# A written table of every engine's order in a fused kernel of two attentions and an expert layer

## The chip, the cores and the metric

The kernel runs on one core of one Trainium2 chip. The metric is the device time of one execution, in microseconds (us). It stands for eight batch entries, each taken through both layers.

## The reference

Eight inputs x[512, 256] pass through two layers, each an attention with a residual followed by a small mixture of experts with a residual and a layer norm. Cut to what is computed (names as in the text below):

```python
# layer A: local attention, 16 heads of 16, over 44 fixed offsets
idx = t - offsets                      # 0..40, 96, 128, 384
scores = (q[t] . (k[idx] * (1 + scale_embed))) / 4 + pos_bias
out = softmax(scores, valid only) @ v[idx];  x = x + out @ w_out
# layer B: causal attention, 16 heads of 16, full softmax
x = x + softmax(mask(Q @ K.T / 4)) @ V @ Wo + bo
# behind each of the two: experts (F)
cont = sigmoid(ln(x) @ enc_W + enc_b) @ s2c_W + s2c_b
gates = top-2 of softmax(tanh(cont @ rW1 + rb1) @ rW2 + rb2), renormalised
moe = sum over 8 experts of gate * (relu(cont @ We1 + be1) @ We2 + be2)
x = x + layernorm(sigmoid(sigmoid(moe @ c2s_W + c2s_b) @ dec_W + dec_b))
```

Each attention works on the layer-normed x. The softmax over the offsets keeps the invalid ones out.

## The kernel before, in words

The work is cut into calls. A call A0 to A7 is the local attention of one batch entry, B0 to B7 the causal one, F0 to F14 an expert layer on all 512 rows, and the last expert layer is split by rows into G0 and H0. The attention calls run in the order A0, A1, B0, A2, B1, A3, ..., A7, B6, B7; expert call F(n) belongs to the n-th of them. Setup work (S0) prepares weights.

A call is a list of phases, and a phase has one block on each engine that it needs. `local_phases()` (line 151), `causal_phases()` (line 209) and `expert_phases()` (line 281) list them, each block with a length in us and with the blocks that it needs. The phases that the text speaks of:

- every call: `stats` and `xn` (VectorE: moments, and the normalised rows), between them `pow` (GpSimd: the power -1/2, line 1112), `turn` (TensorE transposes xn; ScalarE copies the high part, VectorE the rest).
- A: `qk` and `v` (projections, 6 and 12 matmuls in parts), `prod` 0 to 23 (VectorE multiplies q with shifted k, line 1495, in one of four buffers of which the first six use two; TensorE sums them over the head with 32-column matmuls, line 1817), `sT` (ScalarE reads the sums), `tS` 0 to 3 (TensorE transposes scores back; VectorE subtracts the maximum), `p` (ScalarE exp), `write` and `read` (SP: through a band in DRAM, lines 1003 and 1015), `pA` (four per tile) and `pB` (two per tile) (TensorE transposes of the band; pA is copied by ScalarE, pB by VectorE, line 1508), `far` (GpSimd), `oT` (TensorE: weights times values, line 1857), `on`, `oNT`, `pr` (back to rows, normalise, output projection, and its addition to x on VectorE).
- B: `qk`, `v`, `mid` and `lo` (parts of q and k), `out` and `stack` (SP: through DRAM), `S` (h, n) (raw scores of head h, read by VectorE for their maximum, line 1546), `mx`, `mT` (the maxima), `ST` (scores again, with the maximum; ScalarE exp, line 1261), `PV` (times values, line 1924), `oT`, `on`, `oNT`, `pr`.
- F, G, H: `enc`, `cont`, `rh`, `lg`, `hid` 0 to 15, `gexp`, `gates`, `gT`, `gb` 0 to 3, `eo` 0 to 3 (line 2004), `c2s` 0 to 3, `dec` 0 to 3 (line 2017, read by ScalarE at 1318), `stat_2`, `stats_2`, `pow_2`, `close` (VectorE: eight operations, lines 1658 and 1663), `ln_b`.

`ordered()` (line 553) makes one sequence of phases for each engine before the program is built, and `play()` (line 665) issues them in that sequence; an engine runs its instructions strictly in order and waits at each for its semaphores. In the kernel before, `ordered()` is a list scheduler: over all lines of phases (`LINES`, `line_of`: phases of one line keep their order on an engine) it repeatedly takes the one that could start first by the lengths, in steps of `TICK`, and among equals that with the least value of `urgency`:

```python
return PULL.get((u.stage, engine), {}).get(kind, 0) + CALL_PULL[u.stage][u.nth] - DEPTH * rank[x]
```

It also deals out PSUM. There are eight banks; each fill (`fills_of`, line 505) takes the bank that by these times comes free first, and a TensorE phase waits for the read of the previous fill of its bank. `tiled` (line 547) says which TensorE phases use 32 columns (prod, PV, eo, and oT of A); a change between the two kinds is counted with `LOAD`, 0.1 us.

Of the kernel before, what the change touches and what calls it, by code (L numbers as in the profile page):

```python
# [10 lines left out]
KD = D // P  # L11
# [197 lines left out]
def causal_phases():  # L209
# [17 lines left out]
    def raw(h, n):  # L227
        p.put(("S", h, n), ("PE", (0.2, 0.25, 0.1)[n], ("stack", h // 4, "DMA")), ("DVE", (0.64, 0.76, 0.38)[n]))
# [52 lines left out]
def expert_phases(u):  # L281
# [66 lines left out]
def calls():  # L348
# [7 lines left out]
    for n, (s, b) in enumerate(attention):  # L356
# [15 lines left out]
PULL = {
    ("A", "ACT"): {"turn": -3740, "qk": 3450, "v": 7757, "sT": -22585, "p": 13945, "pA": 3082, "oT": 96},
    ("A", "DVE"): {"stats": 140, "xn": 2038, "turn": 2193, "prod": 35768, "tS": 114, "far_den": 5983, "on": 506, "pB":
        -5782},
    ("A", "PE"): {"turn": -113, "qk": -2033, "prod": -4258, "v": 631, "tS": 4572, "pA": 40058, "oT": -843, "on":
        -3957, "pB": -4279, "oNT": -1418, "pr": 17255},
    ("B", "ACT"): {"turn": -5547, "qk": 8234, "v": 4, "mid": 52473, "mT": -1384, "ST": -6937, "oNT": -662},
    ("B", "DVE"): {"xn": 3983, "turn": -7085, "qk": 7430, "lo": 39969, "S": 25692, "mx": -12749, "on": -44209, "pr":
        -19135},  # L380
    ("B", "PE"): {"turn": 1730, "qk": 698, "v": 18127, "S": 16062, "mT": -18702, "ST": 508, "PV": -18360, "on": 3000,
        "oNT": -9107, "pr": -36358},
    ("F", "ACT"): {"turn": 987, "enc": 11802, "rh": -15332, "gexp": -30393, "gT": 139, "gb": -5, "c2s": -436, "dec":
        -3660},
    ("F", "DVE"): {"stats": -834, "turn": -9252, "cont": -7533, "lg": 123, "gates": 13, "ln_b": 36405, "eo": 2081,
        "stat_2": 4374, "stats_2": 158, "close": 1024},
    ("F", "PE"): {"turn": -4264, "enc": -56, "cont": -6069, "rh": -2313, "lg": -1789, "hid": 614, "gT": 549, "gb":
        398, "eo": 6748, "c2s": 97, "dec": 28381},
    ("G", "ACT"): {"turn": 18, "enc": -4058, "hid": 8310, "gexp": -40073, "gT": 4276, "gb": -9624, "c2s": 2438, "dec":
        -6296},  # L390
    ("G", "DVE"): {"xn": 6177, "turn": -2826, "cont": 2128, "lg": -3648, "gates": -3938, "ln_b": 772, "eo": -1686,
        "stat_2": -1352, "stats_2": 2754, "close": 1107},
    ("G", "PE"): {"turn": 4056, "enc": -589, "rh": -1479, "lg": -5887, "hid": 833, "gT": -10537, "c2s": 2443, "dec":
        -5041},
    ("H", "ACT"): {"turn": -4999, "enc": 12534, "cont": -5593, "rh": 3682, "hid": 3563, "gexp": 369, "gT": -23, "gb":
        2745, "c2s": 9098, "dec": 2772},
    ("H", "DVE"): {"stats": 5091, "xn": -6925, "turn": 6486, "lg": 2574, "gates": 10217, "ln_b": -881, "eo": 589,
        "stat_2": 3881, "stats_2": -1711, "close": -1578},
    ("H", "PE"): {"turn": -556, "enc": -989, "cont": 68, "rh": -3401, "lg": -1167, "hid": 54485, "gb": 2610, "eo":
        3106, "c2s": 1768, "dec": -725},  # L400
    ("setup", "ACT"): {"qkv_w": -15380, "tables": -1580, "scaled": 2439, "rounded": 426, "ready": 6274},
    ("setup", "DVE"): {"qkv_w": -13016, "slots": 40, "split": 2565, "biases": -1469},
    ("setup", "PE"): {"slots_pe": -33, "tables_pe": -16970, "sums": 3953, "ready_pe": -6774},
}
# [148 lines left out]
def ordered():  # L553
# [34 lines left out]
    for x in blocks:
        if x not in rank:
            ranked(x)  # L590

    def urgency(x):

        u, name, engine = x
        kind = name[0] if isinstance(name, tuple) else name
# [1524 lines left out]
```

How the kernel before makes its waits and increments, by code:

```python
        @block.sync  # L970
# [10 lines left out]
            load_weights("A", SETUP_W, qkv_loaded)  # L981
            sp.dma_start(kept[:, 0:A_W], kept_dram[:, 0:A_W]).then_inc(pack_a_loaded, 16)
            sp.dma_start(setup_only[:, 0:S_W], setup_dram[:, 0:S_W]).then_inc(pack_s_loaded, 16)
            sp.dma_start(setup_only[:, S_W:SETUP_W], setup_dram[:, S_W:SETUP_W]).then_inc(pack_b_loaded, 16)
            sp.dma_start(kept[:, A_W:KEPT_W], kept_dram[:, A_W:KEPT_W]).then_inc(pack_b_loaded, 16)
            load_weights("F", SETUP_W + 2 * QKV_W, pack_b_loaded)
            load_weights("B", SETUP_W + QKV_W, pack_b_loaded)
            load_x(1)
            load_x(2)
            sp.wait_ge(setup_pool, 1)
            w = (BW + 1) * H // 8
            for i in range(TT):
                sp.dma_start(band_dram[i, :].rearrange("(t r w) -> t r w", t=P, r=8),
                             kT[:, 0:w].unsqueeze(1).broadcast_to([P, 8, w])).then_inc(setup_band, 16)
            sp.wait_ge(pack_a_loaded, 16)
            def write_band(u, k):
                sp.wait_ge(*SETTLED)
                sp.wait_ge(*nth(u, "pa_ready", k + 1))
                dst = band_dram[k, :].rearrange("(t r) -> t r", t=P)[:, 0:NEAR * H]
                sp.dma_start(dst, p_nat[:, k % 2, 0:NEAR, :].rearrange("p j h -> p (j h)")
                             ).then_inc(sem["A"]["band_written" + PARITY[k % 2]], 16)
# [104 lines left out]
            def power(u, norm, which=""):  # L1109
                pool.wait_ge(*nth(u, "var" + which, 1))
                rows = rows_in(u)
```

## Time and profile before

| | us |
|---|---|
| median of 3 runs | 1700.02 |
| lowest and highest | 1699.19, 1702.94 |
| the profiled execution, its time | 1698.63 |
| its span, first to last instruction | 1696.5 |
| TensorE matmuls busy in the span | 1540.2 |
| VectorE busy | 1264.5 |
| ScalarE busy | 815.3 |
| GpSimd busy | 157.5 |

The profile is of one execution. PE is TensorE's matmuls, PEld its weight loads (beside the matmuls), DVE is VectorE, ACT ScalarE, POOL GpSimd, SP SyncE (it issues the DMAs). An engine's idle time is what lies between its instructions, and the profile names for each such wait the instruction whose semaphore ended it. "L1817" is line 1817 of the kernel. Most instructions have operands named by the buffer they lie in: arena_AB holds nearly all buffers of both attentions, arena_F those of the experts, bank is PSUM.

### The profile page before, as it was taken

Reading aid. Unit: us, or ns where it says so; the run is one execution under the profiler, and the core shown is the slowest. Engines: PE = TensorE matmul, PEld = TensorE weight load, DVE = VectorE, ACT = ScalarE, POOL = GpSimd, SP = SyncE. Lnnn points to the kernel's source line nnn. Section 1 sums busy time; section 2 is a strip of 40 time slices with the busy share of each in tenths; the row PEclk is TensorE's granted clock in tenths of the full one; section 3 lists DMA queues with packets and bytes.
Section 4 is the critical chain, followed back from the end, with each engine's and each line's share of the span. In section 5 each row is a group of like instructions: output and inputs, shape, how many; then the busy total and the mean of one; then the engine's idle time right before and its main releaser. Section 6 shows DMA issues by size and latency. Waiting matters only on the chain.

```text
span 1696.5 us, 29589 instructions
## 1 busy us (share of the span) xinstructions
PE 1540.2 (91%) x11156; PEld 948.2 (56%) x11171; DVE 1264.5 (75%) x3077; ACT 815.3 (48%) x1546; POOL 157.5 (9%) x160
## 2 busy tenths in 40 slices
PE   5589889998999989999899998999999999898988
PEld 3174575456744566544665557545674456556556
DVE  6959766996578957799578975699657895755834
ACT  4043445526364454536455263552636445364545
POOL 1010110100101010020200101010010111000000
PEclk9899999999999999999999999999999999899999
DMA  9040360006400163002610055000640015305000
GB/s 323 26 163 15 118 196 2 12 6 226 112 2 16 41 221 76 3 15 95 203 43 3 15 188 150 2 5 13 215 123 2 16 55 195 78 2 150 3 14 14
DMA packets 50715, 133.93 MB, mean 79 GB/s; under 512 B 6320, under 2 KB 22640, under 8 KB 46096
## 3 DMA queue, kind: packets, MB, share of 16 engines
q1 hardware_dynamic: 50576, 132.03, 24.4%
q8 instruction: 92, 1.51, 0.4%
q14 instruction: 47, 0.39, 0.1%
HBM read 80.86 MB, written 46.04 MB: 75 GB/s over the span
## 4 chain that ended last, share of the span: by engine, by line
PE 58%; DVE 30%; ACT 4%; POOL 4%; issue 3%; DMA 0%; DVEq 0%; POOLq 0%; ACTq 0%
PE bank L1728 24%; DVE arena_AB L1495 12%; PE bank L2017 7%; PE bank L2004 5%; PE bank L1817 4%; POOL rstd_F L1112 3%; PE bank L1837 3%; PE bank L1889 3%; DVE bank L1546 3%; PE bank L1754 2%; PE bank L1924 2%; PE bank L1857 2%; PE bank L1901 2%; POOL rstd_AB L1112 1%; DVE arena_AB L1447 1%
## 5 line engine op out<-in xcount | busy, mean ns | idle before, releaser
L1495 DVE TENSOR_TENSOR arena_AB<-qT,kT 128x2048 f32<-128x2048 f32 (+3 forms) x240 | 399.7, 1714 | 10.6 <-ACT kT L1189 6.5
L1546 DVE CUSTOM_DVE_ANT_0 bank<-bank,causal_b 128x512 f32<-128x512 f32 (+3 forms) x512 | 233.6, 523 | 71.1 <-PE bank L1889 70.2
L1817 PE MATMUL bank<-arena_AB,slot_w 128*32 128x512 f32 x1408 | 196.4, 613 | 46.1 <-DVE arena_AB L1495 46.0
L1261 ACT ACTIVATE arena_AB<-bank 128x512 f32<-128x512 f32 (+1 forms) x352 | 169.1, 588 | 95.7 <-PE bank L1905 95.1
L1296 ACT ACTIVATE arena_F<-bank,kept 128x512 f32<-128x512 f32 (+1 forms) x256 | 156.2, 682 | 14.4 <-PE bank L1728 12.2
L1112 POOL TENSOR_TENSOR rstd_F<-var_eps_F,minus_half 128x4 f32<-128x4 f32 (+1 forms) x34 | 58.7, 1727 | 987.0 <-DVE var_eps_F L1411 987.0
L1728 PE MATMUL bank<-cont_hi,by_cont 128*128 128x512 f32 (+3 forms) x289 | 119.1, 416 | 7.9 <-DVE arena_AB L1546 7.0
L2017 PE MATMUL bank<-kept,arena_F 128*128 128x256 f32 x512 | 121.0, 381 | 2.2 <-ACT arena_F L1313 1.3
L1728 PE MATMUL bank<-arena_F,kept 128*128 128x512 f32 (+1 forms) x272 | 117.1, 573 | 1.2 <-DVE arena_F L1645 1.2
L1817 PEld LDWEIGHTS bank<-arena_AB,slot_w 128*32 128x32 f32 x1408 | 37.3, 109 | 140.3 <-DVE arena_AB L1495 82.8
L2004 PE MATMUL bank<-arena_F,kept 128*64 128x512 f32 (+1 forms) x512 | 115.1, 586 | 0.2 <-ACT arena_F L1296 0.2
L1728 PE MATMUL bank<-cont_lo,by_cont 128*128 128x512 f32 (+3 forms) x289 | 109.1, 382 | 0.0
L1901 PE MATMUL bank<-arena_AB 99*128 99x256 bf16 (+3 forms) x512 | 104.6, 301 | 0.2
L2017 PEld LDWEIGHTS bank<-kept,arena_F 128*128 128x128 f32 x512 | 92.6, 189 | 19.4 <-issue 2.0
L1924 PE MATMUL bank<-arena_AB,V_b 128*32 128x512 f32 (+3 forms) x1024 | 89.2, 440 | 4.5 <-ACT arena_AB L1261 3.7
L1889 PE MATMUL bank<-arena_AB 96*128 96x512 bf16 (+3 forms) x512 | 89.3, 306 | 1.1 <-DMA arena_AB<-ones_b 0.4
L1213 ACT COPY arena_AB<-bank 128x512 f32<-128x512 f32 x128 | 69.0, 593 | 36.8 <-PE bank L1837 36.3
L1905 PE MATMUL bank<-causal_T,ident_b 128*128 128x128 bf16 (+2 forms) x352 | 85.9, 244 | 0.0
L1400 DVE BATCH_NORM_STATS2 stats_F<-arena_F 128x6 f32<-128x256 f32 x62 | 26.2, 424 | 79.6 <-ACT arena_F L1318 79.5
L1901 PEld LDWEIGHTS bank<-arena_AB 99*128 99x128 bf16 x512 | 44.0, 98 | 69.8 <-issue 45.3
L1202 ACT ACTIVATE arena_AB<-bank,kept 128x512 f32<-128x512 f32 (+1 forms) x48 | 33.5, 697 | 102.9 <-PE bank L1824 102.7
L1640 DVE SCALAR_TENSOR_TENSOR arena_F<-bank,kept,arena_F 128x512 f32<-128x512 f32 (+1 forms) x68 | 48.4, 717 | 41.0 <-ACT arena_F L1309 29.7
(243 smaller groups left out, 2775.0 us busy)
## 6 DMA issues: line engine op xcount, KB each, us to landing
arena_AB<-band SPq DMA_DIRECT2D x32, 1344.0 KB, 6.9
arena_AB<-stacks SPq DMA_DIRECT2D x64, 384.0 KB
stacks<-qT SPq DMA_DIRECT2D x48, 256.0 KB, 2.8
band<-arena_AB SPq DMA_DIRECT2D x32, 328.0 KB, 5.3
stacks<-xnT SPq DMA_DIRECT2D x32, 256.0 KB, 2.6
band<-kT SPq DMA_DIRECT2D x4, 1352.0 KB, 20.1
stacks<-xn SPq DMA_DIRECT2D x16, 256.0 KB, 6.9
v<-V SPq DMA_DIRECT2D x8, 306.0 KB
```

Source lines behind the costliest of these rows:

```text
L1112: nc.gpsimd.tensor_tensor(norm.rstd[:, rows], norm.var[:, rows], minus_half[:, rows], ALU.pow).then_inc(sem[u.stage]["rstd" + which], 1)
L1261: nc.scalar.activation(p_T[n % RS][:, cols[0]:cols[-1] + 1, 0:w], ps[:, 0:len(cols) * w].rearrange("p (c q) -> p c q", c=len(cols)), ACT.E ...
L1296: nc.scalar.activation(hid_of(u)[:, n % RH, cols], ps[:, 0:w], ACT.Relu, bias=c("be1", n, 1)).then_inc(read, 1)
L1495: ins = nc.vector.tensor_tensor(prod[SET_AT[i]][:, col:col + c, :], qT[:, hf, :].unsqueeze(1).broadcast_to([P, c, T]), k, ALU.mult)
L1546: ins = nc.vector.tensor_tensor_reduce(out=s, in0=s, in1=causal[:, (TT - 1 - i) * P:T], scale=-1.0, scalar=BIG, op0=ALU.add, op1=ALU.min, ...
L1728: ins = nc.tensor.matmul(out(ps), w, x, start=n == 0, stop=n == len(pairs) - 1)
L1817: ins = nc.tensor.matmul(ps[HS * col:HS * (col + 1), :], slot_w[:, slot(n), :], prod[SET_AT[i]][:, col, :], start=r == 0, stop=False, skip ...
L1889: ins = nc.tensor.matmul(ps[:, at:at + (i + 1) * P], stacks[0:K, h // 4, 0, h % 4, i * P:(i + 1) * P], stacks[0:K, h // 4, 1, h % 4, 0:(i ...
L1901: nc.tensor.matmul(ps[:, at * w:(at + 1) * w], stacks[0:K + 3, g, 1, col, k * P:(k + 1) * P], stacks[0:K + 3, g, 0, col, k * P:T], start=a ...
L1924: ins = nc.tensor.matmul(ps_o[HS * col:HS * (col + 1), k * P:T], V_b[:, k, columns_of(4 * g + col)], p_T[n % RS][:, col, 0:w], start=k == ...
L2004: ins = nc.tensor.matmul(ps[M * e:M * (e + 1), 0:width], we2[:, 2 * n + e, k, :], hid_of(u)[:, (4 * n + 2 * e + k) % RH, cols], start=k == ...
L2017: ins = nc.tensor.matmul(ps[:, 0:D], t_moe[:, k, n * P:(n + 1) * P], dec_w[:, k, :], start=k == 0, stop=False)
```

## The change

`ordered()` no longer searches. The sequence of each engine stands in a table, `ORDERS`. A token such as `A3.1x4` means: the next four phases of line 1 of call A3. The tables `PULL`, `CALL_PULL`, `TICK`, `DEPTH` and `CLOCK` are gone, and so are `ranked` and `urgency`. What is left of `ordered()` plays the table against the lengths to find the bank of each fill. The lengths are changed too. No phase, instruction, operand or buffer is added or removed.

```diff
@@ lengths
-    p.put("pow", ("POOL", 1.0, ("stats", "DVE")))
+    p.put("pow", ("POOL", 1.3, ("stats", "DVE")))
...
-        p.put(("pr", i), ("PE", 0.78 if far else 0.89, ("oNT", i, "ACT")), ("DVE", 0.36))
+        p.put(("pr", i), ("PE", 0.87 if far else 0.98, ("oNT", i, "ACT")), ("DVE", 0.36))
...
-        p.put(("qk", m), ("PE", 1.29, *turned), ("ACT", 0.48))
+        p.put(("qk", m), ("PE", 1.4, *turned), ("ACT", 0.48))
...
-            p.put(("eo", n), ("PE", us(1.87, 0.15), *needs),
+            p.put(("eo", n), ("PE", us(1.79, 0.05), *needs),
...
@@ orders
-LOAD, CLOCK = 0.1, 1.0
-TICK, DEPTH = 0.02, 12.72
-PULL = {
...
-}
+LOAD = 0.1
+ORDERS = {
+    "DVE":
...
+    "SP":
...
+ }
@@ def ordered():
-    followers = {x: [] for x in blocks}
...
-    first = {x: urgency(x) for x in blocks}
...
+    order, lanes = {}, {}
+    for e, text in ORDERS.items():
+        lanes[e] = []
+        at = {line: 0 for line in queues[e]}
+        for token in text.split():
+            line, _, number = token.partition("x")
+            call, _, which = line.partition(".")
+            u = CALL_OF[call]
+            for _ in range(int(number or 1)):
+                lanes[e].append(queues[e][u, int(which)][at[u, int(which)]])
+                at[u, int(which)] += 1
+        order[e] = [x[0:2] for x in lanes[e]]
...
+    def advance(e):
...
+            for fill, (_, n) in zip(names, banks):
+                reader_of[n] = (x[0], x[1], reader) if isinstance(reader, str) else (x[0], *reader)
+                fills[x[0], fill] = (n, used[n])
                 used[n] += 1
```

Spelled out for call A3, from the last product to oT1, the TensorE sequence of the kernel before and of the table (four phases in a row are shortened to their range):

```
before: prod23 F4.rh F4.hid0-3 F4.lg F4.hid4-7 tS0 tS1 tS2 F4.eo0 eo1 hid8-9 gT0 hid10-12 gb0-3
        hid13-15 eo2 eo3 tS3 pA0,0-2 F4.c2s0-3 pA0,3 F4.dec0-3 oT0 pA1,0-2 on0 pA1,3 pB1,0-1 oT1
table:  prod23 F4.rh F4.hid0-4 F4.lg F4.hid5-7 eo0 eo1 gT0 hid8-10 gb0 gb1 hid11-13 gb2 hid14-15
        gb3 eo2 eo3 tS0 tS1 F4.c2s0-3 tS2 tS3 F4.dec0-3 pA0,0-3 oT0 pA1,0-3 pB1,0-1 on0 oT1
```

Behind oT3 of A3, on TensorE:

```
before: oNT2 oT3 pr2 on3 A4.turn0-1 oNT3 pr3 A4.qk...
table:  oT3 oNT2 on3 pr1 pr2 oNT3 pr3 A4.turn0-1 B2.S0,0 ...
```

On VectorE, from the last raw score of B1 to the products of A3 and the normalised rows of F4, and SP's sequence for A3:

```
before: S15,2 mx1 prod1 F3.stat_2,0 prod2 stat_2,1-3 stats_2 prod3 close prod4 B2.stats prod5 B2.xn
        prod6-9 B1.on0-1 prod10 on2 pr0 prod11 on3 pr1 prod12 pr2-3 B2.turn0-1 F4.stats prod13 F4.xn
table:  S15,2 F3.stat_2,0-2 mx1 stat_2,3 stats_2 prod0 close B2.stats prod1 prod2 B2.xn prod3-8
        B1.on0-1 prod9 on2-3 prod10-11 B2.turn0-1 pr0-3 prod12 F4.stats prod13 F4.xn
SP before: B2.out0 write0 B2.out1 read0 write1 read1 B2.out2 write2 write3 read2 read3
SP table:  B2.out0 B2.out1 B2.out2 write0 write1 read0 read1 write2 write3 read2 F4.store read3
```

At the start, on TensorE and on VectorE:

```
before: A0.qk0 qk2 qk1 qk3 v0 v1 prod0 prod1 ...   | xn qkv_w slots turn0 turn1 prod0 ...
table:  A0.qk0 qk2 qk1 qk3 prod0 prod1 v0 prod2 ... | xn qkv_w turn0 turn1 slots prod0 ...
```

The calls A2, A4 and A6 have the same shape as A3 behind eo3; A5 keeps tS0 to tS2 before eo3.

## Rows read from the trace of the kernel before

**Rows 1.** The page: span, and busy time of each engine.

```profile
span 1696.5 us, 29589 instructions
PE 1540.2 (91%) x11156; PEld 948.2 (56%) x11171; DVE 1264.5 (75%) x3077; ACT 815.3 (48%) x1546; POOL 157.5 (9%) x160
```

**Rows 2.** Busy time by stage: stretch, its length, engines, granted clock, DMA share, GB/s.

```profile
0.00:130.00 130.00, 85.53 (x738) 51.99 (x738) 96.25 (x138) 43.10 (x73) 15.65 (x28) 0.93 0.50 167
130.00:317.00 187.00, 172.41 (x1216) 104.99 (x1218) 146.60 (x355) 87.53 (x158) 16.07 (x17) 0.97 0.23 75
317.00:1325.00 1008.00, 945.56 (x6894) 581.88 (x6900) 779.10 (x1890) 495.52 (x930) 100.00 (x90) 0.99 0.24 75
...
1325.00:1696.50 371.50, 336.68 (x2324) 209.32 (x2317) 242.56 (x698) 189.12 (x385) 25.73 (x25) 0.96 0.19 60
```

**Rows 3.** The page: the chain that ended last, by engine.

```profile
PE 58%; DVE 30%; ACT 4%; POOL 4%; issue 3%; DMA 0%; DVEq 0%; POOLq 0%; ACTq 0%
```

**Rows 4.** TensorE's waits from 317 to 1325: total us, times, longest us.

```profile
PE bank L1817 <- DVE arena_AB L1495: 20.7, 25, 1.6
PE bank L1857 <- DVE arena_AB L1508: 17.4, 12, 3.1
PE bank L1736 <- DVE xn L1433: 7.1, 5, 1.6
```

**Rows 5.** VectorE in order of time: start, length, operation, idle time before it.

```profile
622.79 1.67 DVE L1663 SCALAR_TENSOR_TENSOR x_second<-arena_F,rstd_F,x_second 128x256 f32<-128x256 f32 x4
624.50 0.88 DVE L1508 COPY arena_AB<-bank 40x320 f32<-40x320 f32 x2
```

**Rows 6.** TensorE in order of time, 608 to 634.

```profile
610.84 1.97 PE L2017 MATMUL bank<-kept,arena_F 128*128 128x256 f32 x8 [0.59 <-ACT arena_F L1313]
...
618.39 1.08 PE L1857 MATMUL bank<-arena_AB,V 128*32 128x128 f32 x32
619.40 1.62 PE L1837 MATMUL bank<-kept,arena_AB 128*128 128x128 f32 x12
...
625.70 1.94 PE L1857 MATMUL bank<-arena_AB,V 128*32 128x128 f32 x32 [3.08 <-DVE arena_AB L1508]
```

**Rows 7.** Busy time by stretch, columns as in rows 2.

```profile
624.00:632.00 8.00, 6.30 (x82) 5.77 (x83) 3.10 (x12) 2.13 (x4) 1.96 (x3) 0.57 0.63 225
...
514.00:586.00 72.00, 67.74 (x471) 36.00 (x468) 66.84 (x95) 28.56 (x56) 8.94 (x3) 1.00 0.05 16
```

**Rows 8.** VectorE in order of time, three of its five waits from 510 to 560.

```profile
518.48 0.43 DVE L1400 BATCH_NORM_STATS2 stats_F<-arena_F 128x6 f32<-128x256 f32 x1 [1.42 <-ACT arena_F L1318]
...
533.37 1.38 DVE L1433 TENSOR_SCALAR xn<-x_third,mv_AB,rstd_AB 128x256 f32<-128x256 f32 x4 [0.90 <-POOL rstd_AB L1112]
...
558.77 1.39 DVE L1433 TENSOR_SCALAR arena_F<-x_second,mv_F,rstd_F 128x256 f32<-128x256 f32 x4 [0.90 <-POOL rstd_F L1112]
```

**Rows 9.** GpSimd's power at three places, in order of time.

```profile
42.21 2.45 POOL L1112 TENSOR_TENSOR rstd_AB<-var_eps_AB,minus_half 128x4 f32<-128x4 f32 x1 [34.04 <-DVE var_eps_AB L1411]
...
519.61 2.98 POOL L1112 TENSOR_TENSOR rstd_F<-var_eps_F,minus_half 128x4 f32<-128x4 f32 x1 [69.17 <-DVE var_eps_F L1411]
...
642.90 1.02 POOL L1112 TENSOR_TENSOR rstd_AB<-var_eps_AB,minus_half 128x4 f32<-128x4 f32 x1 [6.27 <-DVE var_eps_AB L1411]
```

**Rows 10.** TensorE in order of time: tS0 to tS2 of A3.

```profile
589.04 1.99 PE L1791 MATMUL bank<-kept,arena_AB 128*128 128x128 f32 x18
```

**Rows 11.** SP's reads of the band: read1 of A3 and its landing, both of A1.

```profile
603.61 0.32 SPq L1015 DMA_DIRECT2D arena_AB<-band  x1
...
DMA to landing us min/median/max: 7.1/7.9/8.6
...
197.84 2.27 SPq L1015 DMA_DIRECT2D arena_AB<-band  x2
...
DMA to landing us min/median/max: 6.3/7.0/7.7
```

**Rows 12.** VectorE at the start, the products behind the first two.

```profile
26.89 13.30 DVE L1495 TENSOR_TENSOR arena_AB<-qT,kT 128x2048 f32<-128x2048 f32 x6 [1.47 <-PE bank L1817]
```

More of the change, by code:

```diff
@@ L227, in raw @@
     def raw(h, n):
-        p.put(("S", h, n), ("PE", (0.2, 0.25, 0.1)[n], ("stack", h // 4, "DMA")), ("DVE", (0.64, 0.76, 0.38)[n]))
+        p.put(("S", h, n), ("PE", (0.216, 0.219, 0.109)[n], ("stack", h // 4, "DMA")), ("DVE", (0.64, 0.76, 0.38)[n]))
     def maxima(hf):
@@ L368 @@
 AFTER = {"PE": 0.2, "DVE": 0.13, "ACT": 0.16, "POOL": 0.1, "SP": 0.0, "DMA": 0.0}
-LOAD, CLOCK = 0.1, 1.0
-TICK, DEPTH = 0.02, 12.72
-PULL = {
[L373 to L403, printed above, removed]
-}
@@ L588, in ordered @@
[L588 to L595, printed above, removed]
-        return PULL.get((u.stage, engine), {}).get(kind, 0) + CALL_PULL[u.stage][u.nth] - DEPTH * rank[x]
-    first = {x: urgency(x) for x in blocks}
-    done, free, order, fills = {}, {e: 0.0 for e in queues}, {e: [] for e in queues}, {}
+    order, lanes = {}, {}
[9 more added lines that the diff above has]
+                at[u, int(which)] += 1
+        assert all(at[line] == len(of) for line, of in queues[e].items()), e
+        order[e] = [x[0:2] for x in lanes[e]]
@@ L600, in ordered, with ready @@
+    done, free, head, fills = {}, {e: 0.0 for e in lanes}, {e: 0 for e in lanes}, {}
     used = [0] * BANKS
     reader_of = [(SETUP, "biases", "DVE") if n in SETUP_BANKS else None for n in range(BANKS)]
-    heads = {e: {line: 0 for line in of} for e, of in queues.items()}
-    def start_of(x):
-        u, name, engine = x
-        t = RELEASE.get((u, name), 0.0) if engine in ("DVE", "ACT") else 0.0
+    def ready(x):
+        t = RELEASE.get((x[0], x[1]), 0.0) if x[2] in ("DVE", "ACT") else 0.0
@@ L608, in start_of @@
         for y in waiting[x]:
+            if y not in done and y[2] == "DMA":
+                landed = ready(y)
+                if landed is None:
+                    return None
+                done[y] = landed + blocks[y]
             if y not in done:
@@ L611, in start_of @@
             t = max(t, done[y])
-        if engine == "PE" and u is not SETUP:
-            number = len(fills_of(u.stage, name)[0])
-            if number:
-                ready = banks_ready()
-                if len(ready) < number:
-                    return None
-                t = max(t, ready[number - 1][0])
         return t
@@ L659, in ordered @@
+    while any(head[e] < len(lanes[e]) for e in lanes):
+        moved = False
+        for e in lanes:
+            while e != "PE" and advance(e):
+                moved = True
+        moved = advance("PE") or moved
+        assert moved, {e: lanes[e][head[e]] for e in lanes if head[e] < len(lanes[e])}
     return order, fills
+CALL_OF = {u.stage + str(u.nth): u for u in ATTENTION + EXPERT_CALLS} | {"S0": SETUP}
 ORDER, FILLS = ordered()
```

100 lines of the change are left out of this document (32 added, 68 removed), and 135 rows, old and new, of the table ORDERS.

## Prediction

> **What bounds the kernel now.** I read the busy shares first. The profiled execution spans 1696.5 us, and TensorE's matmuls fill 1540.2 us of it, VectorE 1264.5 us; ScalarE and GpSimd have room [rows 1]. The difference for TensorE, 156 us, is all that an order of work can win, as the same instructions run before and after. The busy time by stage says where it lies [rows 2]: 44.5 us in the first 130 us, 14.6 us up to 317, 62.4 us in the 1008 us from 317 to 1325, 34.8 us in the last 371.5 us. The middle stage is one pattern of about 202 us, played five times: the products and output of a local-attention call A(n), a causal call B(n-1) and two expert calls. Per pattern TensorE idles 12.5 us. The chain that ended last runs 58% through TensorE and 30% through VectorE [rows 3]: neither is the bound alone, they hand the chain to each other. TensorE's waits in the middle stage name the hand-overs [rows 4]: 20.7 us for products (five waits per pattern), 17.4 us for the copy of pB before oT, 7.1 us for the normalised rows before turn.
>
> **What the change does and doesn't.** All phases stay; only their order on each engine moves, and the PSUM bank of each fill follows from a replay. The new lengths alone move nothing that runs (they now only choose banks). Spelling the table out against the old planner's order, 808 of TensorE's 2346 phases change rank, 317 of 1266 on VectorE, 363 of 1512 on ScalarE, 22 of 158 on SP, 1 of 82 on GpSimd. Changes between 32-column and full-width phases on TensorE go from 382 to 384: I count nothing for them. I walk the pattern wait by wait, with call A3 (519 to 721).
>
> **1. oT1 behind close.** VectorE has close (four plus four operations) ahead of the two copies of pB1, which end at 625.4 [rows 5]; TensorE, done with pB1,1, stands 3.08 us before oT1 [rows 6]. That time is tied to the end of dec3, since close waits for its statistics. In the old order pA0,0 to pA0,2 run before dec0 to dec3, on0 before pB1,1; the table puts the three behind dec3. on0 only changes places. So three pA of four transposes each, 0.45 us apiece (twelve take 1.62 us with their pipeline's end [rows 6]), move into the gap, and what oT0 then waits for its copies lies inside it too: oT1 starts no earlier behind dec3, but dec3 itself comes 1.35 us earlier. What is late next is still close. dec0's own wait of 0.59 us for c2s3 [rows 6] is filled by tS2 and tS3. 1.35 + 0.59 = 1.94 us in each of five patterns, 9.7 us. oT1's waits (3.1 us in four patterns, 1.7 in one) are 14.1 of the 17.4 us; of the other 3.3, before oT2 and oT3, I take 1.3: 9.7 + 1.3 = 11, **-11 us** (ends: -14 and 0).
>
> **2. The clock behind that wait.** The granted clock from 624 to 632 is 0.57 [rows 7], so most of that stretch is at the 1.2 GHz level; before it the engine had stood 3.08 us. oT1's thirty-two matmuls of pA take 1.94 us there, against 1.08 us for those of oT0 at 2.4 GHz [rows 6]. 6.30 busy us in that window, about 5 of them at half speed, lose some 2.5 us. Four such windows, 10 us. If all waits near it go, it comes back; waits of 1 us remain and the work there is short transposes, so I take half: **-5 us** (ends: -10 and 0).
>
> **3. Products.** TensorE waits 4.1 us per pattern for products [rows 4]. Behind its last raw score VectorE waits 4.5 us up to the normalised rows of F4: 0.42 and 1.42 us for dec's copies, and three times 0.90 us for GpSimd's power [rows 8]. The table has dec0 to dec2 among the raw scores, so the first two go; two products instead of one now stand between B.stats and B.xn, so one 0.90 goes. The other two stay: close still has one product behind its statistics, F4.xn too. prod0 (2.3 us) enters the stretch, and left the raw scores ahead of it, where it made VectorE late by as much: even. VectorE's side gives 2.7 us, TensorE's 4.1 us; both must give. I take 2 us per pattern, nearer to the smaller: **-10 us** (ends: -17 and 0).
> The 0.90 us come from the power taking 2.98 us where a product runs beside it and 1.02 us where none does [rows 9]; the table counts it at 1.3. The Trainium skill (SBUF — State Buffer, SBUF: two separate sides) says that a VectorE operation with two SBUF inputs and a GpSimd one exclude each other, and the later waits until the first has finished. By that rule alone the second product could take the lock again before the power, B.xn would wait its 0.90 us as before, and this term would be -5.5 us. At 42.21, with products back to back, the power took 2.45 us [rows 9], less than two products, so it had its turn after the first; I keep -10.
>
> **4. turn0.** 7.1 us go on xn before turn0, five times [rows 4], as xn comes after pr2's addition and the projection has no other work. The table issues pr1, pr2, oNT3, pr3 in front of turn0. on3 now follows oNT2 at once and waits some 0.5 us for oT3's copy. **-4 us** (ends: -9 and +2). The raw scores S0,0 of B now follow turn1 directly. Their operands come through SP's stack DMA; between its start and S0,0 lie pr0 to pr3, oNT3 and two turns, some 6 us and their waits. The band's reads took 6.3 to 8.6 us to land [rows 11]; an estimate by them is that this just holds, and the far end of +2 is for it.
>
> **5. The band, where the table takes cover away.** tS0 and tS1 move from before eo0 to behind eo3: in the trace tS0 starts at 589.04 and pA1,0 at 619.40, a lead of 30.4 us [rows 6, 10]. In the table lie between them tS0 and tS1 (1.2), a wait of 0.5 for eo3's last addition, c2s (3.4), tS2 and tS3 (1.2), dec (7.4), pA0 (1.8), a wait of 0.9 for its copies, oT0 (1.1): 17.5 us. The chain tS0, p, write, read must fit in it. In call A3 the second read was issued at 603.61 and landed 8.6 us later [rows 11], 23.2 us after tS0: too late by 5.7 us. But there SP had out1 and read0 ahead of write1, and read1 waits for write1. The table's SP order is out0, out1, out2, write0, write1, read0, read1. Call A1 had that order: both reads were issued from 197.84 on and landed within 7.7 us of their issue [rows 11], the later one 10.2 us after p1's end. In the table p1 stands behind c2s3 on ScalarE; tS0, tS1, the wait and c2s before it, with its own length, put its end at some 6.9 us after tS0, an estimate. read1 so lands at 17.1 us, 0.4 before it is needed. read2 and read3 come out about level too. I take 1 us per pattern: **+5 us** (ends: 0 and +35).
>
> **6. Outside the middle.** At the start VectorE's third product waited 1.47 us for TensorE, which did v0 and v1 first [rows 12]; the table puts prod0 and prod1 ahead of v0, and the slot weights behind turn1 (1.3 us). The products up to 73 us are VectorE's alone, so both pass through: **-3 us**. In 130 to 317 dec0 stands between tS1 and tS2 and tS3 behind dec3, so pA0,0 gets 1.8 us more cover against its wait, and v phases fill before oT2: **-3 us** (ends: -6 and 0). The last 371.5 us keep their two hard waits (F14 behind pr3, G behind pr3): **0** (ends: -5 and +5). For waits that I didn't walk, in a third of the phases, **+4 us**.
>
> Sum: -11 - 5 - 10 - 4 + 5 - 3 - 3 + 0 + 4 = -27 us. The execution profiled took 1698.6 us, 2.1 more than its span and 1.4 less than the median of the runs, 1700.0; so 1671.6 for it and **1673 us** as the median.
>
> **Rivals.**
> *The band is late (slower).* Mechanism: pA1,0 of each middle call waits for read1. For it: the lead shrinks by 12.9 us, DMA reads in the trace took up to 8.6 us. Against: A1's order of writes and reads [rows 11]. If the whole old latency remains with read2 and read3 behind it, 7 us per pattern, and the clock stays as it is: +35 in place of +5, 0 in place of -5, so -27 + 30 + 5 = +8: 1708 us. It decides from about 5.4 us of wait per pattern, which is read1 landing 22.9 us behind tS0.
> *VectorE gives it back.* From 510 on VectorE is nearly full; if what products and turn0 win is waited for before prod12 to prod15, and the banks picked by the replay are those read late, terms 2, 3, 4 and the 3 us up to 317 vanish: -27 + 5 + 10 + 4 + 3 = -5: 1695 us. For it: VectorE is busy 66.8 of the 72 us from 514 to 586, beside TensorE's 67.7 [rows 7]. Against: its 2.7 us of removable waits are real.
> *All of it comes.* Clock back in every pattern, prod and turn waits at half their far ends: 1657 us.
> *The order is only different.* The old order came from a search over the same kind of model, each wait reappears elsewhere: 1700 us. Against it stands the plain cover in term 1.
>
> **How the numbers follow.** A measurement of this kernel can tell about 0.2% (3.4 us) from no change. Chances: forecast (1662 to 1686) 0.50; all of it 0.14; VectorE gives it back 0.17; only different 0.08; band late 0.11. Faster takes the first two, 0.14 of the third (its middle lies at the bound), 0.02 of the fourth: 0.80. Same: 0.03 + 0.04 = 0.07. Slower: 0.02 + 0.11 = 0.13. Range: 1652 to 1700, leaving out the lower half of "all of it" and most of the slow cases.
>
> **What would show it.** Right: oT1's wait in A2, A3, A5 and A6 under 1 us and no half clock behind it; waits for products under 2.5 us per pattern; B.xn without a wait for the power; patterns of 196 to 198 us; prod2 at the start without a wait. Wrong: pA1,0 or pA2,0 waiting over 3 us with "issue" or a DMA as its releaser; new waits before F.turn0 or prod15; patterns still 202 us long.

## The result, and the profile after

The changed kernel takes 1649.3 us (median of 4 runs, 1645.2 to 1652.9) against 1699.6 us: the ratio is 0.970, 95% interval 0.9673 to 0.9727. The forecast was 1673, its range 1652 to 1700. The direction was right, the size was not: 50 us less instead of 27.

First the page of the profiled execution: span and busy times, then the chain that ended last, by engine (against [rows 1, 3]).

```profile
span 1647.1 us, 29575 instructions
PE 1531.2 (93%) x11156; PEld 936.3 (57%) x11171; DVE 1261.9 (77%) x3077; ACT 805.7 (49%) x1546; POOL 142.1 (9%) x160
...
PE 64%; DVE 24%; DMA 4%; issue 3%; ACT 2%; POOL 2%; SPq 0%; DVEq 0%; POOLq 0%; ACTq 0%
```

The span is 49.4 us shorter. TensorE runs the same matmuls in 9.0 us less, and its idle time fell from 156.3 to 115.9 us, by 40.4. The chain goes less through VectorE (24% for 30%) and has a new part, DMA with 4%.

Busy time by stage, columns as in [rows 2]; the cuts lie at about the same work as there. The last two rows are the products of A3 and the stretch behind its dec (against [rows 7]).

```profile
0.00:126.00 126.00, 87.92 (x738) 51.77 (x738) 96.53 (x139) 40.94 (x71) 16.20 (x28) 0.92 0.52 172
126.00:308.00 182.00, 168.66 (x1181) 103.83 (x1175) 143.63 (x356) 85.15 (x156) 16.38 (x18) 0.97 0.23 77
308.00:1290.00 982.00, 945.87 (x6980) 575.54 (x6990) 782.04 (x1899) 497.30 (x944) 87.51 (x90) 0.99 0.24 77
1290.00:1647.10 357.10, 328.71 (x2273) 205.19 (x2268) 239.69 (x686) 182.35 (x376) 21.97 (x24) 0.97 0.20 62
520.00:592.00 72.00, 70.28 (x413) 40.00 (x407) 61.81 (x94) 33.95 (x61) 4.35 (x4) 1.00 0.16 58
604.00:612.00 8.00, 6.61 (x103) 5.75 (x104) 3.72 (x10) 3.00 (x6) 0.99 (x2) 0.79 0.70 205
```

In the middle stage TensorE idles 36.1 us in 982 instead of 62.4 in 1008. In 72 us of products VectorE is busy 61.8 us, no longer 66.8, and TensorE 70.3 for 67.7. Its waits in the middle stage, as in [rows 4] (L1895 is the products' line, L1935 that of oT, L1915 of pA, L1814 of turn):

```profile
PE bank L1935 <- DVE arena_AB L1586: 6.0, 10, 2.7
PE bank L1935 <- ACT arena_AB L1291: 3.9, 4, 1.1
PE bank L1814 <- DVE arena_F L1511: 3.8, 5, 1.4
PE bank L1806 <- ACT oNT L1256: 3.7, 8, 0.5
PE bank L1915 <- DMA arena_AB<-band: 3.4, 3, 1.6
```

The line that stood first, 20.7 us for products, is not among them. The copy of pB costs 6.0 us for 17.4. New are ScalarE's copy of pA before oT0, the band, and 3.8 us in five waits for the normalised rows before F.turn0 (arena_F L1511), which the prediction had named as a sign of being wrong. In call A3, TensorE in order of time (against [rows 6]):

```profile
599.03 2.04 PE L1915 MATMUL bank<-kept,arena_AB 128*128 128x128 f32 x16 [0.79 <-issue]
602.06 1.08 PE L1935 MATMUL bank<-arena_AB,V 128*32 128x128 f32 x32 [0.99 <-ACT arena_AB L1291]
604.74 3.32 PE L1915 MATMUL bank<-kept,arena_AB 128*128 128x128 f32 x16 [1.60 <-DMA arena_AB<-band]
...
609.69 1.08 PE L1935 MATMUL bank<-arena_AB,V 128*32 128x128 f32 x32 [0.31 <-issue]
```

oT1 (609.69) waits 0.31 us and runs at full speed; but 0.79 + 0.99 + 1.60 us now stand before pA0,0, oT0 and pA1,0, and pA1 (3.32 us for 2.04) has the slow clock instead. Here the waits are spread rather than gone. In A2 and A6 they also shrink, from 3.4 to 1.4 and from 3.5 to 2.3 us (from eo3 to oT1). A5, whose pA0 the table left ahead of dec, still waits 2.65 us before oT1.

VectorE in call A3, from the first part of close to product 5 (against [rows 8]), and GpSimd's power beside it (against [rows 9]):

```profile
498.99 1.67 DVE L1736 SCALAR_TENSOR_TENSOR arena_F<-arena_F,mv_F,kept 128x256 f32<-128x256 f32 x4
500.69 1.67 DVE L1741 SCALAR_TENSOR_TENSOR x_third<-arena_F,rstd_F,x_third 128x256 f32<-128x256 f32 x4
...
504.47 4.50 DVE L1573 TENSOR_TENSOR arena_AB<-qT,kT 128x2048 f32<-128x2048 f32 x2
508.88 1.37 DVE L1511 TENSOR_SCALAR xn<-x_third,mv_AB,rstd_AB 128x256 f32<-128x256 f32 x4
...
515.21 8.37 DVE L1573 TENSOR_TENSOR arena_AB<-qT,kT 128x2048 f32<-128x2048 f32 x4 [0.56 <-PE bank L1902]
```

```profile
504.50 3.12 POOL L1190 TENSOR_TENSOR rstd_AB<-var_eps_AB,minus_half 128x4 f32<-128x4 f32 x1 [6.93 <-DVE var_eps_AB L1489]
```

xn (508.88) follows its two products with no wait: the power took 3.12 us, less than the two, and was done at 507.62, 0.86 us behind the end of the first product (506.76). So the second product did not pass ahead of it, and the rival of -5.5 us that term 3 named did not come; in A5, whose B.xn kept one product ahead, it still waits 0.90 us. By the Trainium skill (SBUF — State Buffer, SBUF: two separate sides) a VectorE operation with two SBUF inputs and a GpSimd operation that reads SBUF share one pair of ports, and whichever starts first holds it for its whole instruction while the other waits. The 3.12 us for 1.02 agree with that on GpSimd's side; the second product, recorded from 506.68 on, took its usual 2.28 us all the same. At 515.21 VectorE waits for TensorE, which did not happen there before: the roles have changed.

To give each term its size, TensorE's idle time was summed by the phase that follows it; the middle runs here from oT3 of A1 to oT3 of A7, six calls, one more than in [rows 4]. The clock's row is TensorE's busy time on the page: the same matmuls, 9.0 us less. By the granted clock in the trace, the lower level lasted 63.4 us of the span, before 82.4; nearly all of that difference lies in the six calls (10.2 us for 27.3).

| term | forecast, us | measured, us |
|---|---|---|
| 1, before oT | -11 | -10.3 (20.9 to 10.6) |
| 2, clock | -5 | -9.0 (whole kernel) |
| 3, products | -10 | -23.5 (24.8 to 1.3) |
| 4, turn0 of the attentions | -4 | -4.9 (8.5 to 0; 3.6 new, before A's qk) |
| 5, band | +5 | +4.2 |
| 6, start; up to 317; last stage | -3; -3; 0 | -5.8; -4.2; -1.7 |
| not walked | +4 | +5.7 (3.8 of it before F.turn0) |
| sum | -27 | -49.5 |

### The profile page after: what moved, and what is told of

Its sections match the earlier page's. It is cut to its first block, busy times and chain, and to the rows that moved or that the text cites. A ratio compares the mean times of both kernels' runs of the same rounds, so it can differ in the third digit from the quotient of the medians.

```text
span 1647.1 us, 29575 instructions
## 1 busy us (share of the span) xinstructions
PE 1531.2 (93%) x11156; PEld 936.3 (57%) x11171; DVE 1261.9 (77%) x3077; ACT 805.7 (49%) x1546; POOL 142.1 (9%) x160
## 4 chain that ended last, share of the span: by engine, by line
PE 64%; DVE 24%; DMA 4%; issue 3%; ACT 2%; POOL 2%; SPq 0%; DVEq 0%; POOLq 0%; ACTq 0%
PE bank L1806 25%; DVE arena_AB L1573 11%; PE bank L2082 6%; PE bank L1895 6%; PE bank L2095 6%; PE bank L1967 3%; PE bank L1915 3%; PE bank L2002 3%; PE bank L1979 3%; DVE bank L1624 2%; PE bank L1832 2%; DMA arena_AB<-band 2%; POOL rstd_F L1190 1%; PE bank L1935 1%; DVE stats_F L1478 1%
## 5 line engine op out<-in xcount | busy, mean ns | idle before, releaser
L1895 PE MATMUL bank<-arena_AB,slot_w 128*32 128x512 f32 x1408 | 194.0, 614 | 21.6 <-DVE arena_AB L1573 21.3
L1190 POOL TENSOR_TENSOR rstd_F<-var_eps_F,minus_half 128x4 f32<-128x4 f32 (+1 forms) x34 | 43.8, 1287 | 885.9 <-DVE var_eps_F L1489 885.9
L1895 PEld LDWEIGHTS bank<-arena_AB,slot_w 128*32 128x32 f32 x1408 | 38.5, 109 | 111.2 <-issue 64.9
L1967 PE MATMUL bank<-arena_AB 96*128 96x512 bf16 (+3 forms) x512 | 94.9, 303 | 5.7 <-DVE arena_AB L1624 2.2
L1358 ACT ACTIVATE arena_F<-bank,half_enc_b 128x512 f32<-128x512 f32 (+1 forms) x68 | 45.0, 663 | 77.8 <-PE bank L1806 77.5
L1806 PEld LDWEIGHTS bank<-arena_F,kept 128*128 128x128 f32 x272 | 49.0, 190 | 49.5 <-issue 40.2
L1967 PEld LDWEIGHTS bank<-arena_AB 96*128 96x128 bf16 x512 | 42.9, 99 | 59.3 <-issue 31.1
```

What stands on the lines that cost most here:

```text
L1806: ins = nc.tensor.matmul(out(ps), w, x, start=n == 0, stop=n == len(pairs) - 1)
L1895: ins = nc.tensor.matmul(ps[HS * col:HS * (col + 1), :], slot_w[:, slot(n), :], prod[SET_AT[i]][:, col, :], start=r == 0, stop=False, skip ...
L1967: ins = nc.tensor.matmul(ps[:, at:at + (i + 1) * P], stacks[0:K, h // 4, 0, h % 4, i * P:(i + 1) * P], stacks[0:K, h // 4, 1, h % 4, 0:(i ...
```

## The experiments

Experiments on orders are told for call A3 and its neighbours; the same edit stands beside A2 to A7 unless said otherwise. The changed kernel's own interval is 4.6 us wide to each side, so smaller steps against it are read from the traces. Each stretch was put back on all engines, and no run moves TensorE's own sequence alone without a side effect; where the text says what TensorE's order did, it is read from the traces' times. A wait also changes the clock behind it, so TensorE's busy time is given beside its waits where it moved by much.

**Banks or order.** ORDERS holds the old sequences.

```diff
 ORDERS = {
-    (the table's sequences)
+    (the sequences that the list scheduler had found)
 }
```

> The sequences of the kernel before, written as a table in the changed kernel; so only the lengths, and by them the PSUM bank of each fill, differ from before. If the order of work alone made the gain: 1695 to 1704 us, with the waits of before (20.7 us for products in the middle, 3.1 us before oT1). If the banks that the replay picks gave part of it: below 1690 us, with shorter waits at the same places of the sequence.

Measured 1699.2 us, ratio 0.9998 (0.9986 to 1.0009). Waits for products in the middle 24.8 us, 2.9 us before oT1. The new lengths and banks alone bring nothing; the gain comes with the order.

**Where the products' waits went.** The first test moved the last raw scores, and with them mT1, on TensorE and ScalarE.

```diff
 PE:
-... S14,2 S15,0 ST1,2 ST1,3 PV0 S15,1 ST2,0 ST2,1 S15,2 F3.dec3 PV1 PV2 ST3,0 mT1 ST4,0 ...
+... S14,2 ST1,2 ST1,3 PV0 ST2,0 ST2,1 F3.dec3 PV1 PV2 ST3,0 S15,0 S15,1 S15,2 ST4,0 ...
-... PV6 ST7,0 ST8,0
+... PV6 mT1 ST7,0 ST8,0
 ACT:
-... ST3,0 mT1 ST4,0 ...
+... ST6,1 mT1 ST7,0 ...
```

> The changed kernel with one move in each of the calls beside A2 to A7: on TensorE the raw scores of head 15 stand directly before ST4,0, as late as the kernel before had them, and mT1 before ST7,0. Theory 1 (the waits for products went because the table leaves 5 to 7 us more of B's own work behind the last raw score): VectorE starts its products later by some 4 to 5 us per pattern, its margins of 1 to 4 us are used up, and 2 to 4 us of waiting for products come back per pattern: 1662 to 1676 us. Theory 2 (they went because VectorE lost its own waits of 0.42, 1.42 and 0.90 us, as the forecast had it): VectorE catches up, 1647 to 1655 us.

Measured 1703.1 us, outside both expectations; the experiment is no clean test. Its waits in the middle stage:

```profile
PE bank L1983 <- DMA arena_AB<-maxima: 20.5, 5, 4.8
PE bank L1899 <- DVE arena_AB L1577: 8.0, 2, 4.4
```

Behind mT1 hangs a trip of the maxima through DRAM, for which ST8 now waits up to 4.8 us. Waits for products came back too (12.5 us over the six calls), but before product 0, which VectorE makes behind the last raw score. And the same matmuls are 22.6 us longer busy (1553.8 for 1531.2), as the lower clock level lasts 116.8 us instead of 63.4. So of the 54 us the maxima and the clock have over 20 each, and the products half as much.

Then the stretches, one at a time, with the old sequences on all engines between two points of time; 1815 positions differ from the table in the first, 488 in the second, 2321 in the third. The edit on TensorE:

```diff
 weights_old: B's S0,0 to PV15 as before, behind it the table
+PV12 PV13 ST14,0-1 ST15,0 PV14 PV15 prod5 on0 on1 prod6-8 oNT0 ... B2.turn0-1 pr2 pr3 prod9-11 ...
 rows_old: the table up to PV14, behind it as before
+... prod4 PV14 prod5 prod6 PV15 prod7 on0 on1 prod8 prod9 oNT0 ... prod10 pr2 oNT3 B2.turn0-1 pr3 prod11 prod12 B2.qk0 ...
 products_old: both
+PV12 prod5 PV13 ST14,0-1 ST15,0 prod6 PV14 PV15 prod7 on0 on1 prod8 prod9 oNT0 ...
```

> The changed kernel, but in six patterns the stretch from B's first raw score S0,0 to its PV15 in the sequence of before, on all engines; products, output and turn stretches stay as in the table. Theory 1 (the gain on products is made in this stretch, by what stands behind the last raw score): the waits for products return nearly whole, 3 to 4 us per pattern, 1663 to 1675 us. Theory 2 (it is made behind PV15, where the table puts the turns, q, k and v of the next B ahead of product 9 or 12): under 6 us return, 1649 to 1655 us.

> The changed kernel, but in six patterns the stretch from B's PV15 to the last product in the sequence of before, on all engines (the turns, q, k and v of the next B again behind products 10 to 12); what stands ahead of PV15 stays as in the table. Theory 3, formed from the last call (a wait for a product is VectorE's time since the last raw score less TensorE's own work since then; both sides add up): VectorE's lead of 2.7 us and product 5 behind PV15 stay, only products 8, 9 and 15 lose cover: some 1 us of waits per pattern and the old waits before turn0: 1652 to 1662 us. Theory 4 (the work put ahead of products 8 and 9 is what hides them): 3 us or more of waits for products per pattern return, 1665 us or more.

> The changed kernel, but in six patterns the whole stretch from B's first raw score to the last product of A in the sequence of before, on all engines. Theory 3 (both sides together hide the products): the waits for products return in full, 18 to 21 us in the middle, where the first half alone gave back 4: 1680 to 1690 us. If what ends the waits lies outside this stretch (dec, close, the turn stretch): products wait under 10 us and the time stays under 1675 us.

Measured 1674.7 us (ratio 0.9851, 0.9828 to 0.9873), 1666.1 (0.9812, 0.9793 to 0.9832) and 1684.3 (0.9915, 0.9899 to 0.9931). The waits for products from 317 us on, in the same order:

```profile
PE bank L1891 <- DVE arena_AB L1569: 4.8, 7, 1.1
```

```profile
PE bank L1900 <- DVE arena_AB L1578: 9.1, 11, 3.0
```

```profile
PE bank L1892 <- DVE arena_AB L1570: 20.7, 25, 1.6
```

rows_old fits neither expectation: its time lies above the one and its waits, some 2 us per pattern, between the two. They are uneven. In A3 and A4 about 1 us came back, as the first expected. In A6 and A7 it was 3.6 and 3.9 us, and 5.3 us of these stand before product 6, since VectorE's old sequence makes B's normalised rows ahead of that product again (in A6 it was behind it, in A7 behind product 8):

```profile
1108.86 1.38 DVE L1516 TENSOR_SCALAR xn<-x_third,mv_AB,rstd_AB 128x256 f32<-128x256 f32 x4 [0.90 <-POOL rstd_AB L1195]
1110.16 4.49 DVE L1578 TENSOR_TENSOR arena_AB<-qT,kT 128x2048 f32<-128x2048 f32 x2
...
1112.50 0.88 PE L1900 MATMUL bank<-arena_AB,slot_w 128*32 128x512 f32 x4 [2.97 <-DVE arena_AB L1578]
```

In five of the six calls the edit also put products 5 and 6 ahead of PV15, where the table has them behind it. Beside the waits, TensorE is 10.6 us longer busy than in the changed kernel (1541.8 us; the lower clock level lasts 87.9 us for 63.4).

Undoing the first half brings back 4.0 us of them over the six calls (1.3 to 5.3), undoing the second 12.1, undoing both 23.7: the old line, to the digit of [rows 4]. Neither half alone is the cause; each covers much of what the other leaves open. (weights_old met theory 1 by its time and missed it by its waits for products: what else came back are 7.5 us before A's qk and 5.4 before rh, and 3.2 us more than in the changed kernel stand before PV, where TensorE now waits for ScalarE ahead of the products. In A3 its waits are as long in all as before, 13.2 us for 12.7.) Where the waits go shows when times are counted from the start of the last matmul of the last raw score, S15,2, on TensorE (own work is the time from there, less all its waits):

| | product 7 made | own work to product 7 | own work to product 9 |
|---|---|---|---|
| before, A3 | 31.9 | 28.8 | 31.9 |
| changed, A3 | 29.0 | 30.1 | 38.8 |
| changed, A5 | 32.4 | 31.7 | 48.7 |
| weights_old, A3 | 31.9 | 30.0 | 38.9 |

In A3 VectorE gains 2.9 us and TensorE has 1.3 us more to do first; in A5 VectorE gains nothing (it is 0.5 later) and TensorE has 2.9 more. In weights_old VectorE makes product 7 no earlier than before, and still most waits for products stay away; product 5 stands behind PV15 there. What TensorE has to wait up to a product, at it or at instructions ahead of it, is the producer's time less its own work laid ahead, so a gain on either side counts in full.

**How much room VectorE has.** The same four sums in both kernels, ahead of B's xn.

```diff
+                for i in range(4 if u.stage == "B" and u.nth in range(1, 7) else 0):
+                    nc.vector.tensor_reduce(norm.scrap[:, 8 + i:9 + i], src[:, i, :], AX, ALU.add)
```

> The kernel before, with four sums over 256 columns on VectorE (some 1.2 us, their result unused) ahead of the normalised rows of B1 to B6. Theory 3: from product 5 on no product has a margin (0.1 us each, by the profile), so each pattern grows by the whole dose: six times 1.2, 7 us, 1703 to 1707 us. If VectorE had room there: under 1701 us.

> The changed kernel with the same four sums ahead of the normalised rows of B1 to B6. Theory 3: the products behind them have margins of 0.1 to 2.7 us, product 9 and later 1.3 to 13 us, so most of the dose is swallowed: 1 to 4 us more than the changed kernel, 1650 to 1653 us. If VectorE still sets the pace of the products: 7 us more, 1655 us or above.

Measured 1707.4 us (ratio 1.0057, 1.0033 to 1.0082) and 1654.5 (0.9745, 0.9723 to 0.9768). In the kernel before, product 6 waits longer by the sums' 1.3 us, in each of the six calls:

```profile
539.09 1.07 PE L1819 MATMUL bank<-arena_AB,slot_w 128*32 128x512 f32 x8 [2.87 <-DVE arena_AB L1497]
```

Six such doses are 7.9 us; from oT3 of A1 to oT3 of A7 it takes 9.7 us more (1213.8 for 1204.1), the changed kernel 2.6 us more (1173.0 for 1170.4). But both differences hold a part of the clock: the lower level lasts 13.7 us longer in this stretch with the dose before the change, and 6.5 us less long with it after. In A3 and A7 of the kernel before all 1.3 us stay as wait. In the other four calls a slow piece follows the longer wait of product 6, here in A5 (columns of the second line as in [rows 2]), where the kernel before had a granted clock of 1.00 from 939 to 947:

```profile
943.08 1.50 PE L1819 MATMUL bank<-arena_AB,slot_w 128*32 128x512 f32 x8 [2.86 <-DVE arena_AB L1497]
...
943.00:951.00 8.00, 7.92 (x61) 3.49 (x61) 7.93 (x11) 1.63 (x4) 0.00 (x0) 0.79 0.26 74
```

There some 1.1 us of later waits give way to slower work, while VectorE, busy 7.93 us of 8, goes on setting the pace. After the change TensorE's waits in this stretch grow from 45.6 to 49.7 us, those for products from 1.3 to 3.6. So before the change nothing of the dose was swallowed ahead of product 6, and after it about half was, by the waits. The times can't confirm this: dose_after's median is 5.2 us above the changed kernel's, between the two expectations, and the two ratios to the kernel before differ by 7.6 us, with some 6 us of interval.

**The output stretch.** From the last product to oT3 as before on all engines, SP's queue with them, 727 positions; A3's sequence is the upper one shown with the change.

```diff
-... eo2 eo3 tS0 tS1 F4.c2s0-3 tS2 tS3 F4.dec0-3 pA0,0-3 oT0 pA1,0-3 pB1,0-1 on0 oT1
+... eo2 eo3 tS3 pA0,0-2 F4.c2s0-3 pA0,3 F4.dec0-3 oT0 pA1,0-2 on0 pA1,3 pB1,0-1 oT1
```

> The changed kernel, but in six patterns the stretch from the last product to oT3 in the sequence of before, on all engines (tS0 and tS1 early, pA0,0 to pA0,2 ahead of dec, SP's old sequence). By the forecast's terms 1, 2 and 5 (-11, -5 and +5 for the table): the 3.1 us before oT1 and the slow clock behind it return, 1657 to 1666 us. If the table won nothing there, because what it saved before oT1 went into the waits before pA0,0, oT0 and pA1,0: 1645 to 1653 us.

Measured 1663.2 us (ratio 0.9797, 0.978 to 0.9814), 14 us more: terms 1, 2 and 5 together were sized at 11. Waits before oT in the middle are 22.6 us for 10.6, those before pA 1.2 for 4.2, and the lower clock lasts 9 us longer. In call A3:

```profile
610.22 1.65 PE L1939 MATMUL bank<-arena_AB,V 128*32 128x128 f32 x32 [3.11 <-DVE arena_AB L1590]
```

**SP's queue.** Only SP's sequence as before.

```diff
-B2.out0 B2.out1 B2.out2 write0 write1 read0 read1 write2 write3 read2 F4.store read3
+B2.out0 write0 B2.out1 read0 write1 read1 B2.out2 write2 write3 read2 read3 F4.store
```

> The changed kernel with SP's sequence of before in A2 to A7: out1 and read0 again ahead of write1, and read1 behind it. By the forecast's term for the band (a lead of 17.5 us that the old order of the queue overran by 5.7 us): 3 to 5 us of waiting before pA1,0 in A2, A3, A4 and A6, none in A5 and A7, whose tS0 kept its place: 1660 to 1672 us. If the order of the queue makes no difference to what lands when: 1647 to 1653 us.

Measured 1670.6 us (ratio 0.9836, 0.9809 to 0.9863), inside the expected range, but not by the mechanism expected. TensorE's first wait in the middle, and VectorE in call A2:

```profile
PE bank L1938 <- ACT arena_AB L1294: 14.5, 4, 4.5
```

```profile
402.14 0.96 DVE L1531 TENSOR_TENSOR arena_AB<-bank,arena_AB 128x352 f32<-128x352 f32 x2
408.97 1.09 DVE L1528 TENSOR_REDUCE arena_AB<-bank 128x8 f32<-128x352 f32 x2 [5.87 <-DMA band<-arena_AB]
```

tS3's subtraction stands 5.87 us on VectorE for write1, whose buffer it takes over. Its exponential follows late on ScalarE, and behind that stand dec3's sigmoid and the copies of pA0, for which oT0 waits up to 4.5 us. So what the table's order on SP protects is first write1, not read1. Of the 21 us, TensorE's waits before oT0 are 10.6 (14.5 for 3.9), and 9.1 us are longer busy time (1540.3 for 1531.2), the slow clock behind such waits above all.

**The clock behind a wait.** The kernel before, with transposes put into oT1's wait of four calls.

```diff
+                    if i == 1 and u.nth in (2, 3, 5, 6):
+                        for _ in range(26):
+                            nc.tensor.transpose(ps[:, 0:P], ident, ident)
```

> The kernel before, with 26 transposes of 128 columns on TensorE, whose result is overwritten, in the wait of 3.1 us before oT1 of A2, A3, A5 and A6; nothing waits for them, and oT1 can start no earlier. If the wait alone brings the half clock behind it (term 2 of the forecast): no half clock behind oT1 in these four calls, oT1 in about 1.1 us instead of 1.9, and 8 to 10 us less, 1689 to 1693 us. If the clock falls there for what the engine does, waits or not: the same windows, 1698 to 1702 us.

Measured 1695.6 us (ratio 0.9979, 0.9963 to 0.9996): 2 to 4 us instead of 8 to 10. In call A3, oT1 and the stretch behind it, then the one behind turn0's wait of 1.37 us:

```profile
622.55 1.08 PE L1860 MATMUL bank<-arena_AB,V 128*32 128x128 f32 x32
```

```profile
624.00:632.00 8.00, 7.31 (x121) 6.46 (x116) 2.70 (x9) 3.89 (x8) 4.89 (x8) 1.00 0.52 165
638.00:646.00 8.00, 5.97 (x25) 4.46 (x24) 5.77 (x16) 1.44 (x3) 0.48 (x1) 0.79 0.90 221
```

The slow clock behind oT1 is gone (oT1 in 1.08 us, not 1.94; granted clock 1.00, not 0.57), in all four calls, so the wait does cause it. But a shorter slow piece appears behind the next wait, before turn0, where the kernel before had a granted clock of 1.00 (640 to 652 us).

The same in the changed kernel, in 17 waits:

```diff
+            def pass_time(u, kind, n, ps):
+                for _ in range(FILL.get((u.stage + str(u.nth), kind, n), 0)):
+                    nc.tensor.transpose(ps[:, 0:P], ident, ident)
```

> The changed kernel, with transposes of 128 columns, whose result is overwritten, in 17 of TensorE's waits of 0.6 to 5.4 us (before turn0 of F2, F4, F6, F8, F13 and F14, before pA0,0 or pA3,0 or pA1,0 of A1 to A4, before oT of A2 to A7), as many as fit in each. If the half clock follows such waits: the windows at 198, 604, 826, 1000, 1399, 1410 and 1509 us go or shrink, and as in the kernel before part of it comes back behind the next wait: 1638 to 1645 us. If the clock falls for another reason: the same windows, 1647 to 1652 us.

Measured 1645.3 us (ratio 0.9695, 0.9674 to 0.9716). Between 1000 and 1008 us, behind A5's filled wait, the granted clock is 1.00 for 0.79:

```profile
1000.00:1008.00 8.00, 7.62 (x177) 6.70 (x177) 3.87 (x13) 3.62 (x7) 2.81 (x5) 1.00 1.02 369
```

The lower clock lasts 48.9 us instead of 63.4, and the span is 4.3 us shorter; one new slow stretch of 10 us lies behind a wait for the band at 797 us. By the ratios this can't be told from the changed kernel: no proven gain. Its median lies 0.3 us above the first expectation.

**The start.** Up to tS0 of A0 as before, 66 positions.

```diff
-A0.qk3 slots prod0 prod1 tables v0 prod2 ...
+slots A0.qk0 ... A0.qk3 v0 v1 tables prod0 prod1 prod2 ...
```

> The changed kernel, but up to tS0 of A0 the sequence of before, on all engines (v0 and v1 ahead of the products, the slot weights ahead of turn1 on VectorE). By the forecast's term for the start (-3): 1651 to 1655 us. If the start as traced, whose waits went from 43.0 to 37.2 us, is all made by this stretch: 1655 to 1658 us. If it is made behind tS0: 1647 to 1651 us.

Measured 1654.1 us (ratio 0.9742, 0.9726 to 0.9759). oT3 of A1 comes 6.9 us later than in the changed kernel, the span is 4.3 us longer. That fits the term of -3 or somewhat more, made ahead of tS0; the median is 4.8 us above the changed kernel's, about as wide as the interval.

## Why the prediction was right, and where it was wrong

**Term 3 is the step that failed.** It put VectorE's removable waits (2.7 us) beside TensorE's (4.1 us) and said "both must give", and took 2 us per pattern. That held TensorE's own work ahead of each product fixed, while the same table moves it: to product 7 it grows by 0.7 us or more (1.3 in A3, 2.9 in A5), to product 9 by 7 us in A2 and A3 and nearly 17 in A5, because ST3 or ST4 to ST6 stand behind the last raw score, product 5 behind PV15, and the next B's turns ahead of product 8 or 9. The forecast followed VectorE's sequence through the products and never TensorE's. All 20.7 us of [rows 4] went, with 4.1 us in A7 that the forecast had in no term; even the term's far end, -17, was too near. Of the 22.5 us missing, 13.5 are this term. VectorE's own 2.7 us came in A3 nearly as counted (2.9 to product 7), with xn's wait gone. How the 13.5 us divide between the two engines' sequences stays open, since every run that moved one moved the other too.

**Term 2** had the mechanism right (the experiments with filled waits) and its size too small: it took half of the 10 us as its share, and 9.0 came. The gain lies where the term looked: in the six calls the lower level lasts 10.2 us for 27.3, and outside them 53.2 for 55.1. In A2 and A6 no slow piece is left; in A3 a shorter one stands behind pA1's wait and in A5 behind oT1's.

**Term 1 and term 5** were near in size (-10.3 and +4.2), and out_old confirms their sum. Two details were wrong. oT1's wait fell under 1 us in A2, A3 and A6 only, not in A5, where the table kept pA0 ahead of dec; the profile after shows it as 2.65 us. And in A3 the time saved before oT1 stands before three other phases.

**Term 4** was right in size, by other waits than told: all 8.5 us before the attentions' turn0 went, and new ones stand before A's qk (3.6 us). The 3.8 us before F.turn0 are in no term: TensorE, which waits less for products, now reaches F.turn0 before F.xn is done.

**Term 6** was low by 2.8 us at the start, by 1.2 up to 317 and by 1.7 at the end.

**The rivals.** The band came late by 4.2 us in all, near the term. SP's order matters more than the term had it: with the old one 21 us are gone, but by write1 and the clock, not by the wait before pA1,0 that the rival priced. "VectorE gives it back" fell: what products won was not waited for later, though the new waits before F.turn0 are a small part of that case. "All of it comes" was the nearest and still 8 us short. Its 1657 does not follow from its words: with products and turn waits midway to their far ends the sum is -38, 1662 us; with the whole far ends it is -44, 1656.

What stays open: how much of the 5.7 us not walked is forced, and how much room VectorE has now, which the dose's medians don't settle.

## What to carry to other kernels

When an order of work changes, what a consumer waits up to a hand-over is to be computed as the producer's ready time less the consumer's own work laid ahead, both counted from one common point; gains on the two sides add, and the smaller one is no bound. Read the sequence of the engine that waits as closely as that of the engine it waits for. And a queue is moved with all that stands behind its slowest transfer: here one write, on SP, reached TensorE over VectorE and ScalarE.

## What the runs showed of the hardware

A filled wait keeps TensorE's clock at its upper level, but the next wait, in call A3 one of 1.37 us that had left no mark before, then brought a slow piece: of 8 to 10 us expected from four filled waits, 2 to 4 came. Product 6's wait left no slow piece in any of six calls when it was 1.56 us long, and one in four of six when it was 2.87. GpSimd's power took 3.12 us beside two products and 1.02 without, and ended 0.86 us behind the first of them.
